# A Mamba block and a mixture of experts in one kernel: the second chunk's norm and convolution put ahead of the first scan, the first step sizes by a folded weight, new sequences on all engines

## The chip, the cores and the metric

The kernel runs on one core of one Trainium2 chip. The metric is the device time of one execution in microseconds: the median of 3 runs of the kernel before is 425.64 us (425.05 to 427.16).

## What is computed

Four sequences of 512 tokens with 128 channels pass through two residual layers, all in fp32:

```
xz = layernorm(x) @ W_in                  # 128 -> 2 * 256; xs and z are its halves
xc = silu(conv4(xs) + conv_b)             # 4 taps over time, each channel by itself
dbl = xc @ W_x                            # 256 -> 64 + 16 + 16: dt's low rank, B, C
dt = softplus(dbl[:, :64] @ W_dt + b_dt)  # 64 -> 256
h[t] = exp(dt * A) * h[t-1] + dt * xc * B # 16 states for each of 256 channels, 512 steps of time
y = (sum over states of h * C + xc * D) * silu(z)
x = x + layernorm(y @ W_out)
x = x + layernorm(shared_ffn(n) + top2_of_8_experts(n)),  n = layernorm(x)   # swiglu, 128 -> 256 -> 128
```

## The kernel before, in words

**The scan.** The state recurrence is cut into 8 passes (`PASSES`): sequence 0 in two passes of 256 tokens with both halves of the channels, sequences 1 and 2 in one pass for each half with all 512 tokens, sequence 3 again in two passes of 256 tokens. A pass has 16 steps, one for each state, so there are 128 steps, numbered 0 to 127. In a step ScalarE (ACT) makes the decay `da = exp(dt * A)` (`decay`, L798), GpSimd (POOL) makes `dbx = u * B` for two steps at a time (`inject`, L1202 and L1208), VectorE (DVE) runs the recurrence along time (`scan`, L992) and multiplies with C (`weigh`, L1013 and L1016), and TensorE (PE) adds the result, turned, into `y_ps` (`add_states`, L615). `da` has three buffers and `dbx` and `hc` two, so ACT can be three steps ahead of DVE.

**What feeds it.** A chunk is what gets its inputs at once: chunks 0 and 1 are the two halves of sequence 0, chunks 2 to 4 the sequences 1 to 3 (`CHUNKS`). For a chunk k, `stats_a` (DVE) and `norm_a` (POOL) normalise x, PE turns it ("xn"), ACT keeps the rounded part `xnt_hi` and DVE the rest `xnt_lo`; PE does the four taps as matmuls with folded weights ("c0a" to "c1b"), ACT the silu into `xc`; PE makes `dbl`, ACT copies it out; PE makes dt's input ("dt0", "dt1"), and softplus is an Abs and a Relu, an Exp, an Ln (`log_of_exp`, L870) on ACT and two operations on POOL (`step_sizes`, L1245 and L1247; for chunk 0 on DVE in `first_steps`). B and C go to DRAM and come back repeated over all partitions: SyncE (SP) stores them (L557) and loads 10 pieces (`load_bc`, L536), of 256 or 512 KB for chunks 0 and 1.

**The feed-forward part.** Each block of tokens that is through the scan (`BLOCKS`, 6 of them) is normalised, routed, and goes through 9 feed-forward nets: PE makes gates and ups (L623), ACT the silu (L812), DVE the product (L1026), PE "down" (L691), ACT the weighting (L830), POOL the sum (L1219). Its weights arrive as raw fp32 by two loads of 1152 KB, `gate_t` and `up_t` (L541), into the same place (`ffn_raw`, the ring); 8 "split" steps on ACT (`ffn_hi`, L842) and 8 on POOL (`ffn_lo`, L1296) cut them in two parts. Splits 0 to 3 need `gate_t`, splits 4 to 7 need `up_t`, and `up_t` is asked for only when POOL has done splits 0 to 3:

```
if (i := ACT_TICKS.at("split", g)) is not None:
    hi, lo, raw = split_piece(i)
    act.wait_ge(ld_ffn[2 * i // SPLITS], 16)
    high(hi, raw).then_inc(ffn_w_hi, 1)
if SP_TICKS.at("up_w", g) is not None:
    sp.wait_ge(ffn_w_ready, SPLITS // 2)
    load_ffn(1)
```

**What sets the order.** Every engine runs one sequence, in order. Step m of the scan stands at tick 32 m (`weigh` 16 later), and `PE_TABLE`, `ACT_TABLE`, `DVE_TABLE`, `POOL_TABLE` and `SP_TABLE` give the tick of every other piece of work; between two ticks nothing is reordered. `BANK_OF_TURN` gives the PSUM bank of each of PE's results. An ACT function of another table set than the last one (Exp; Silu; Ln) needs a table load first, which the build puts in; before there are 88 of them.

Of the kernel before, what the change touches and what calls it, by code (L numbers as in the profile page):

```python
# [57 lines left out]
    "c0a": (-190, -7, 385, 1441, 2369),
    "c1a": (-180, -6, 417, 1505, 2531),
    "gate0": (-5, -4, 481, 1633, 2657),  # L60
    "dbl": (-170, -2, 578, 1634, 2659),
    "dt0": (-160, -1, 641, 1697, 2691),
    "c0b": (-1000, -1000, 386, 1442, 2401),
    "c1b": (-1000, -1000, 449, 1537, 2593),
    "y": (482, 1121, 1569, 2113, 2625, 3045, 3585, 4068),
    "out": (545, 1154, 2146, 3141, 3713, 4071),
# [14 lines left out]
    "down": (867, 993, 1089, 1153, 1185, 1218, 1249, 1282, 1284, 1667, 1858, 1921, 1922, 1985, 2018, 2209, 2210,  # L81
             2211, 2660, 2817, 2881, 3010, 3137, 3170, 3234, 3298, 3329, 3427, 3490, 3586, 3681, 3746, 3778, 3844,
             3905, 4001, 4067, 4074, 4075, 4076, 4080, 4086, 4088, 4091, 4092, 4097, 4102, 4105, 4108, 4111, 4113,
             4115, 4117, 4118),
# [28 lines left out]
DVE_TABLE = {
    "stats_a": (-210, -3, -1, 849, 1682),
    "xn": (-200, -2, 401, 1361, 2385),
    "y": (529, 1073, 1553, 2081, 2577, 3106, 3585, 4083),
    "stats_b": (593, 1217, 2241, 3234, 3761, 4086),
    "stats_c": (673, 1297, 2353, 3298, 3810, 4088),
    "x2": (769, 1345, 2449, 3377, 3953, 4091),
    "sort": (801, 1362, 2497, 3426, 4002, 4093),  # L120
    "sum": (850, 1425, 2545, 3490, 4033, 4095),
# [1259 lines left out]
```

## Time and profile before

| | |
|---|---|
| median of 3 runs | 425.64 us |
| the profiled execution, its own time | 428.69 us |
| its span, from the first to the last instruction | 426.9 us |
| busy in the span: PE, DVE, ACT, POOL | 347.5, 336.0, 343.9, 288.9 us |
| mean granted TensorE clock | 0.91 of full speed |

A profile shows one execution. A row of a timeline gives the start, the time that it took, the engine, the line in the code, the operation with what it writes and reads, and in brackets how long the engine had been idle and what it then waited for. "Releaser" is the instruction that ended an idle time. Busy time is counted per engine. SPq is SP's issuing of transfers; how long a transfer then takes to land is a column of its own view. PE's records overlap in time: an fp32 matmul makes two of them.

### The profile page before, as it was taken

What the parts mean: (1) busy time and instruction counts of PE and PEld (TensorE: products, weight loads), DVE (VectorE), ACT (ScalarE), POOL (GpSimd) and SP (SyncE); (2) the same over time, 40 slices, a digit from 0 to 9 for tenths busy, and PEclk for the clock granted to TensorE, in tenths of its full rate; (3) what the DMA queues carried; (4) which work ended last, traced back from release to release, by engine and by line L of the source; (5) the groups of instructions that cost most, each with busy time, mean ns of one, the idle gap of its engine ahead of it and who ended that gap; (6) DMA issues with size and microseconds to landing.
All of it is one profiled execution on the core that took longest, in us unless ns stands there. A gap on an engine that the chain in (4) does not pass through costs nothing.

```text
span 426.9 us, 6897 instructions
## 1 busy us (share of the span) xinstructions
PE 347.5 (81%) x2236; PEld 295.6 (69%) x2236; DVE 336.0 (79%) x672; ACT 343.9 (81%) x614; POOL 288.9 (68%) x322
## 2 busy tenths in 40 slices
PE   6447569776789798798767897799999999999992
PEld 6345348366778676587655666688877887899992
DVE  4164998899889979999999967887889899954331
ACT  4648946998999859999938799898989999966642
POOL 4045996979768866896896636857975568456533
PEclk9859558956999979899989999899999999999997
DMA  6295880194600000984000049510000000000000
GB/s 189 52 296 194 272 318 11 48 343 167 237 2 2 2 12 8 305 321 164 2 0 12 1 129 393 195 78 2 0 22 6 2 2 0 2 27 0 8 6 14
DMA packets 16212, 41.01 MB, mean 96 GB/s; under 512 B 1616, under 2 KB 10960, under 8 KB 13488
## 3 DMA queue, kind: packets, MB, share of 16 engines
q1 hardware_dynamic: 16176, 40.57, 27.4%
q8 instruction: 18, 0.29, 0.3%
q14 instruction: 18, 0.15, 0.1%
HBM read 39.25 MB, written 1.31 MB: 95 GB/s over the span
## 4 chain that ended last, share of the span: by engine, by line
ACT 47%; PE 21%; issue 12%; POOL 10%; DVE 8%; DMA 1%; POOLq 0%; SPq 0%; ACTq 0%; DVEq 0%
PE shared L623 12%; ACT da L798 11%; ACT L798 8%; ACT L812 6%; ACT ring L812 5%; ACT ffn_one L830 4%; PE shared L691 4%; DVE da L992 4%; POOL dbx L1208 3%; PE y_ps L615 2%; POOL ffn_sum L1219 1%; ACT L870 1%; POOL ffn_lo L1296 1%; ACT u L853 1%; DMA ring<-w_in 1%
## 5 line engine op out<-in xcount | busy, mean ns | idle before, releaser
L992 DVE TENSOR_TENSOR_SCAN da<-da,dbx 128x256 f32<-128x256 f32 (+1 forms) x128 | 118.8, 951 | 7.1 <-ACT da L798 4.4
L798 ACT ACTIVATE da<-dt,a_neg 128x256 f32<-128x256 f32 (+1 forms) x192 | 96.9, 542 | 21.7 <-DVE hc L1013 13.7
L615 PE MATMUL y_ps<-ident,hc 128*128 128x128 f32 x512 | 84.7, 298 | 34.4 <-DVE hc L1016 17.2
L615 PEld LDWEIGHTS y_ps<-ident,hc 128*128 128x128 f32 x512 | 63.5, 151 | 52.4 <-DVE hc L1016 23.8
L1202 POOL TENSOR_TENSOR dbx<-u,bc 128x1024 f32<-128x1024 f32 x32 | 75.7, 2371 | 29.0 <-DVE da L992 29.0
L1208 POOL TENSOR_TENSOR dbx<-u,bc 128x1024 f32<-128x1024 f32 x31 | 73.5, 2373 | 21.7 <-DVE da L992 21.3
L623 PE MATMUL shared<-x2t_hi,ffn_hi 128*128 128x256 f32 (+1 forms) x216 | 79.4, 368 | 9.7 <-ACT ring L812 7.7
L691 PE MATMUL shared<-down_sb,ring 128*128 128x128 f32 x576 | 75.7, 282 | 6.5 <-ACT ring L812 3.2
L691 PEld LDWEIGHTS shared<-down_sb,ring 128*128 128x128 f32 x576 | 70.4, 195 | 12.0 <-issue 6.9
L623 PE MATMUL shared<-x2t_lo,ffn_hi 128*128 128x256 f32 (+1 forms) x216 | 70.7, 327 | 0.0
L623 PE MATMUL shared<-x2t_hi,ffn_lo 128*128 128x256 f32 (+1 forms) x216 | 70.6, 327 | 0.0
L1026 DVE TENSOR_TENSOR ring<-ring,shared 128x512 f32<-128x512 f32 x72 | 49.0, 680 | 27.0 <-PE shared L623 25.7
L1219 POOL TENSOR_TENSOR ffn_sum<-ffn_sum,ffn_one 128x256 f32<-128x256 f32 (+1 forms) x48 | 44.0, 917 | 26.5 <-ACT ffn_one L830 25.8
L623 PEld LDWEIGHTS shared<-x2t_hi,ffn_hi 128*128 128x128 f32 x216 | 42.9, 198 | 18.7 <-ACT ring L812 12.0
L1013 DVE TENSOR_TENSOR hc<-da,bc 128x512 f32<-128x512 f32 x64 | 44.0, 688 | 6.9 <-PE y_ps L615 5.3
L798 ACT ACT_TABLE_LOAD x37 | 47.5, 1283 | 0.7
L830 ACT ACTIVATE ffn_one<-shared,comb 128x128 f32<-128x128 f32 x128 | 37.7, 368 | 12.4 <-PE shared L691 11.9
L812 ACT ACTIVATE ring<-shared 128x512 f32<-128x512 f32 x72 | 41.4, 596 | 6.8 <-PE shared L623 5.4
L1016 DVE TENSOR_TENSOR hc<-da,bc 128x512 f32<-128x512 f32 x64 | 43.7, 683 | 1.6 <-PE y_ps L615 0.9
L623 PEld LDWEIGHTS shared<-x2t_hi,ffn_lo 128*128 128x128 f32 x216 | 42.6, 197 | 3.2
L992 DVE TENSOR_TENSOR_SCAN da<-da,carry,dbx 128x256 f32<-128x256 f32 x64 | 44.5, 741 | 0.3 <-ACT da L798 0.3
L623 PEld LDWEIGHTS shared<-x2t_lo,ffn_hi 128*128 128x128 f32 x216 | 42.9, 199 | 1.1
(139 smaller groups left out, 514.6 us busy)
## 6 DMA issues: line engine op xcount, KB each, us to landing
bc<-bc_scratch SPq DMA_DIRECT2D x18, 1024.0 KB, 7.4
bc<-bc_scratch SPq DMA_DIRECT2D x24, 512.0 KB, 7.8
bc<-bc_scratch SPq DMA_DIRECT2D x8, 256.0 KB, 5.5
ring<-gate_t SPq DMA_DIRECT2D x1, 1152.0 KB, 12.2
down_sb<-down_t SPq DMA_DIRECT2D x1, 1152.0 KB, 12.0
ring<-up_t SPq DMA_DIRECT2D x1, 1152.0 KB, 7.9
x<-x_in SPq DMA_DIRECT2D x3, 256.0 KB, 4.4
ring<-conv_t SPq DMA_DIRECT2D x1, 512.0 KB, 4.6
```

The costliest lines, as they stand in the source:

```text
L615: final = nc.tensor.matmul(y_ps[:, i * P:(i + 1) * P], hc[:, m % 2, i * P:(i + 1) * P], ident[:], is_transpose=True, start=False, stop=(n ...
L623: final = nc.tensor.matmul(dst, w, v, start=(start and i == 0 and j == 0), stop=(stop and i == len(pairs) - 1 and j == 2))
L691: final = nc.tensor.matmul(ps[:, i * P:(i + 1) * P], ring[:, v % UNIT_RING, at:at + P], down_sb[:, e, k, :], start=(k == 0), stop=(k == 1))
L798: final = nc.scalar.activation(da[m % DA_RING][:, i * size:(i + 1) * size], dt[:, rot(s, c), pass_tokens(p)], ACT.Exp, scale=a_neg[:, c, n ...
L812: nc.scalar.activation(ring[:, v % UNIT_RING, 0:n], at("g", b, q)[:, 0:n], ACT.Silu).then_inc(free_of("g", b, q), 1)
L830: final = nc.scalar.activation(ffn_one[:, j % 2, t, :], ps[:, i * P:(i + 1) * P], ACT.Copy, scale=comb[:, b % 2, t, e - 1:e])
L992: final = nc.vector.tensor_tensor_scan(da[m % DA_RING][:, cols_i], da[m % DA_RING][:, cols_i], dbx[:, m // 2 % 2, m % 2, cols_i], carry[:, ...
L1013: nc.vector.tensor_tensor(hc[:, m % 2, :], da[m % DA_RING][:], bc[:, 1, n, :], ALU.mult).then_inc(hc_ready, 1)
L1026: nc.vector.tensor_tensor(unit, unit, at("u", b, q)[:, 0:unit_cols(b)], ALU.mult).then_inc(free_of("u", b, q), 1)
L1202: nc.gpsimd.tensor_tensor(dbx[:, m // 2 % 2], u[:, r:r + 1, :].to_broadcast([P, 2, TOKENS]), bc[:, 0, n:n + 2, :], ALU.mult).then_inc(dbx_ ...
L1208: nc.gpsimd.tensor_tensor(dbx[:, m // 2 % 2, :, 0:2 * size].rearrange("p n (c t) -> p n c t", c=HALVES), u[:, rot(s, 0):rot(s, 0) + HALVES ...
L1219: nc.gpsimd.tensor_tensor(ffn_sum[:, b % 2, tl], ffn_sum[:, b % 2, tl], ffn_one[:, (N_EXPERTS * b + e - 1) % 2, tl], ALU.add).then_inc(ffn ...
```

## The change

Six things change.

1. **Start of chunk 0.** ACT takes `xnt_hi` first, then the taps, then the gate weights. DVE makes half of the tap products, then `xnt_lo`, then the other half; the rest of `split_w_in` becomes `first_rest`, later.
2. **Folded weight.** A new input `w_xt` (64 x 256) and a matmul give `w_fold = W_x[:, :64] @ W_dt` on the device, which lives in `yd` until that is needed; dt of chunk 0 then comes from `xc` by 4 matmuls with 128 rows of weights in place of 2 with 64 that read the copied `dbl`.
3. **Chunk 1 earlier.** Its statistics, norm, turning and convolution stand ahead of step 0 on DVE, POOL and PE; its `xnt_hi` is copied by DVE in `first_steps` in place of ACT.
4. **Loads.** `w_dt` and `w_xt` come ahead of `w_x`.
5. **Sequences.** All tables and `BANK_OF_TURN` are new. On ACT the table loads go from 88 to 66, by pass from 4, 8, 12, 10, 8, 12, 12, 14 to 4, 6, 10, 4, 10, 8, 8, 8, with 5 before step 0 and 3 after step 127 in both.
6. **End.** Behind step 127 PE has 64 "down" matmuls in place of 72 and 156 of gates and ups in place of 192; behind the router's matmuls of the last block 36 in place of 52, and 108 in place of 120.

```diff
-    "xn": (-200, -8, -3, 962, 1793),
+    "xn": (-200, -150, 65, 514, 1635),
...
-    "split": (257, 289, 290, 321, 513, 514, 545, 546),
+    "split": (193, 257, 258, 289, 385, 450, 545, 674),
...
+        w_fold = yd[:, :, 0:D_INNER]
+        w_xt_sb = yd[0:DT_RANK, 0, D_INNER:]
...
+            sp.dma_start(w_dt_sb[:], w_dt).then_inc(ld_w_dt, 16)
+            sp.dma_start(w_xt_sb, w_xt).then_inc(ld_w_xt, 16)
             sp.dma_start(w_x_sb[:], w_x).then_inc(ld_w_x, 16)
-            sp.dma_start(w_dt_sb[:], w_dt).then_inc(ld_w_dt, 16)
...
+            def fold():
+
+                pe.wait_ge(ld_w_dt, 16)
+                pe.wait_ge(ld_w_xt, 16)
+                for h in range(HALVES):
+                    final = nc.tensor.matmul(y_ps[:, h * D_INNER:(h + 1) * D_INNER], w_xt_sb[:, h * P:(h + 1) * P],
+                                             w_dt_sb[:], start=True, stop=True)
+                final.then_inc(folded, 1)
+
             def step_inputs(k, i):
+                n = len(chunk_tiles(k)) * P
                 if k == 0:
-                    pe.wait_ge(ld_w_dt, 16)
+                    pe.wait_ge(fold_ready, 1)
+                    ps = take("dt", k, i)
+                    for c in range(HALVES):
+                        for h in range(HALVES):
+                            final = nc.tensor.matmul(ps[:, c * n:(c + 1) * n], w_fold[:, h, c * P:(c + 1) * P],
+                                                     xc[:, h, chunk_cols(k)], start=(h == 0), stop=(h == 1))
+                    final.then_inc(full_of("dt", k, i), 1)
+                    return
...
-            act.wait_ge(ld_w_in, 16)
-            high(gate_w_hi[:], w_in_raw[:, D_INNER:]).then_inc(w_in_hi, 1)
-            for i in range(2):
-                act.wait_ge(taps_raw, i + 1)
-                high(tap_hi[:, 2 * i:2 * i + 2], tap_raw[:, 2 * i:2 * i + 2]).then_inc(w_in_hi, 1)
...
+            def split_w_in():
+                for i in range(2):
+                    act.wait_ge(taps_raw, i + 1)
+                    high(tap_hi[:, 2 * i:2 * i + 2], tap_raw[:, 2 * i:2 * i + 2]).then_inc(w_in_hi, 1)
+                act.wait_ge(ld_w_in, 16)
+                high(gate_w_hi[:], w_in_raw[:, D_INNER:]).then_inc(w_in_hi, 1)
...
+            def first_rest():
+                dve.wait_ge(w_in_hi, 3)
+                low(gate_w_lo[:], w_in_raw[:, D_INNER:], gate_w_hi[:]).then_inc(w_in_ready, 1)
...
+                dve.wait_ge(folded, 1)
+                nc.vector.tensor_copy(w_fold, half_view(y_ps[:])).then_inc(fold_ready, 1)
...
                 final.then_inc(free_of("dt", 0, 0), 1)
+
+                wait_full(dve, "xn", 1)
+                t0, t1 = PAD + chunk_cols(1).start, PAD + chunk_cols(1).stop
+                nc.vector.tensor_copy(xnt_hi[:, t0:t1], at("xn", 1)[:, 0:t1 - t0]).then_inc(xnt_hi_ready, 1)
+                turned_low(1)
```

DVE ahead of step 0, before. The rows of `first_steps` are the first four, then come the statistics of chunk 1, its `xnt_lo`, the statistics of chunk 2, and the scan of step 0:

```order
L1098 TENSOR_SCALAR dt<-shared,col_sb 128x256 x2
L1104 TENSOR_TENSOR dt<-dt,u 128x2x256
L1107 TENSOR_TENSOR u<-dt,xc 128x2x256
L1112 TENSOR_TENSOR dbx<-u,bc 128x512 x2
L972 BN_STATS bn_a<-x 128x6 x2
L975 BN_AGGR mv_a<-bn_a 128x2 x2
L1030 TENSOR_TENSOR xnt_lo<-shared,xnt_hi 128x256
L972 BN_STATS bn_a<-x 128x6 x4
L975 BN_AGGR mv_a<-bn_a 128x2 x4
L992 SCALAR_TENSOR_TENSOR da<-da,dbx 128x256 x2
```

And now, with the fold's copy as its third row:

```order
L1008 BN_STATS bn_a<-x 128x6 x2
L1011 BN_AGGR mv_a<-bn_a 128x2 x2
...
L1145 COPY yd<-y_ps 128x2x256
L1153 TENSOR_SCALAR dt<-shared,col_sb 128x256 x2
L1159 CAST xnt_hi<-shared 128x256
L1066 TENSOR_TENSOR xnt_lo<-shared,xnt_hi 128x256
L1164 TENSOR_TENSOR dt<-dt,u 128x2x256
L1167 TENSOR_TENSOR u<-dt,xc 128x2x256
L1172 TENSOR_TENSOR dbx<-u,bc 128x512 x2
L1008 BN_STATS bn_a<-x 128x6 x4
L1011 BN_AGGR mv_a<-bn_a 128x2 x4
L1028 SCALAR_TENSOR_TENSOR da<-da,dbx 128x256 x2
```

All of chunk 1's work stands ahead of chunk 0's first product; the statistics of chunk 2 alone are left between it and the scan.

ACT from step 9 on, before (a step is two `da` rows here; `ffn_hi` is a split):

```order
L842 ACTIVATE ffn_hi<-ring 128x576
L798 ACTIVATE da<-dt,a_neg 128x256 x2
L842 ACTIVATE ffn_hi<-ring 128x576 x2
L798 ACTIVATE da<-dt,a_neg 128x256 x2
L842 ACTIVATE ffn_hi<-ring 128x576
L798 ACTIVATE da<-dt,a_neg 128x256 x12
L842 ACTIVATE ffn_hi<-ring 128x576 x2
```

And now, from step 7 on:

```order
L872 ACTIVATE ffn_hi<-ring 128x576
L828 ACTIVATE da<-dt,a_neg 128x256 x4
L872 ACTIVATE ffn_hi<-ring 128x576 x2
L828 ACTIVATE da<-dt,a_neg 128x256 x2
L872 ACTIVATE ffn_hi<-ring 128x576
L828 ACTIVATE da<-dt,a_neg 128x256 x6
L872 ACTIVATE ffn_hi<-ring 128x576
L828 ACTIVATE da<-dt,a_neg 128x256 x4
L898 ACTIVATE u<-u 128x2x256
L900 ACT_TABLE_LOAD
L900 ACTIVATE u<-u 128x2x256
```

Split 4, the first that needs `up_t`, stood behind the decay of step 16 and stands now behind that of step 12; the Exp and Ln of chunk 1 stood behind step 5 and stand now behind step 14.

## Rows read from the trace of the kernel before

**Rows 1.** Windows: busy us of each engine (instructions), granted clock, DMA share, GB/s.
```profile
core 0: us, PE busy (x) PEld busy (x) DVE busy (x) ACT busy (x) POOL busy (x), PEclk, DMA share, GB/s
0.00:28.88 28.88, 13.38 (x76) 11.46 (x77) 10.65 (x35) 14.01 (x25) 6.73 (x24) 0.82 0.58 169
28.88:67.96 39.08, 27.99 (x127) 21.46 (x126) 31.86 (x67) 25.93 (x51) 30.20 (x23) 0.65 0.72 238
67.96:373.81 305.85, 261.24 (x1669) 219.54 (x1668) 274.77 (x518) 276.00 (x473) 226.18 (x221) 0.94 0.24 86
373.81:426.90 53.09, 44.86 (x370) 43.16 (x368) 18.73 (x57) 27.94 (x67) 25.77 (x55) 0.95 0.03 11
```

**Rows 2.** Timeline from the first use of xc to the first scan.
```profile
13.78 1.10 PE L763 MATMUL shared<-xc,w_x_sb 128*96 128x256 f32 x4 [0.93 <-ACT xc L929]
...
15.65 1.10 PE L676 MATMUL shared<-dbl,w_dt_sb 64*128 64x256 f32 x4 [0.77 <-ACT dbl L947]
...
18.31 1.28 ACT L870 ACT_TABLE_LOAD   x1
19.60 0.63 ACT L870 ACTIVATE u<-u 128x512 f32<-128x512 f32 x1
...
21.78 1.29 DVE L1112 TENSOR_TENSOR dbx<-u,bc 128x512 f32<-128x512 f32 x2
...
26.93 0.38 ACT L842 ACTIVATE xnt_hi<-shared 128x256 fp32r<-128x256 f32 x1 [5.19 <-PE shared L629]
27.21 2.46 ACT L798 ACTIVATE da<-dt,a_neg 128x256 f32<-128x256 f32 x6
...
27.69 0.86 DVE L972 BATCH_NORM_STATS2 bn_a<-x 128x6 f32<-128x128 f32 x4
...
28.88 1.25 DVE L992 TENSOR_TENSOR_SCAN da<-da,dbx 128x256 f32<-128x256 f32 x2
```

**Rows 3.** Timeline of SP's issues: start, how long the issuing took.
```profile
17.04 10.35 SPq L536 DMA_DIRECT2D bc<-bc_scratch  x10
27.43 1.62 SPq L541 DMA_DIRECT2D ring<-gate_t  x1
...
36.72 0.32 SPq L557 DMA_DIRECT2D bc_scratch<-dbl  x1
40.46 10.33 SPq L536 DMA_DIRECT2D bc<-bc_scratch  x10
50.83 1.66 SPq L573 DMA_DIRECT2D down_sb<-down_t  x1
59.52 0.35 SPq L541 DMA_DIRECT2D ring<-up_t  x1
```

**Rows 4.** Transfers: KB each, median us from issue to landing.
```profile
ring<-gate_t SPq DMA_DIRECT2D x1, 1152.0 KB, 12.2
down_sb<-down_t SPq DMA_DIRECT2D x1, 1152.0 KB, 12.0
ring<-up_t SPq DMA_DIRECT2D x1, 1152.0 KB, 7.9
```

**Rows 5.** Windows around chunk 1's load of B and C (columns as in rows 1).
```profile
38.00:42.00 4.00, 2.55 (x20) 2.08 (x20) 2.37 (x6) 3.99 (x11) 0.38 (x1) 1.00 0.09 29
42.00:66.00 24.00, 15.26 (x51) 10.72 (x52) 23.29 (x48) 15.38 (x30) 21.92 (x14) 0.51 0.80 270
```

**Rows 6.** Timeline: POOL's pieces, step 13, the splits of up_t, step 16.
```profile
44.48 1.26 POOL L1245 TENSOR_TENSOR dt<-dt,u 128x512 f32<-128x512 f32 x1 [0.51 <-ACT u L870]
...
47.05 2.36 POOL L1208 TENSOR_TENSOR dbx<-u,bc 128x1024 f32<-128x1024 f32 x1
...
61.08 1.27 DVE L992 TENSOR_TENSOR_SCAN da<-da,dbx 128x256 f32<-128x256 f32 x2
...
67.43 1.26 ACT L842 ACTIVATE ffn_hi<-ring 128x576 fp32r<-128x576 f32 x2 [3.32 <-DMA ring<-up_t]
...
67.96 1.39 DVE L992 TENSOR_TENSOR_SCAN da<-da,carry,dbx 128x256 f32<-128x256 f32 x2
```

**Rows 7.** Timeline: the first router matmul of the last block.
```profile
390.49 0.17 PE L729 MATMUL shared<-router_hi,x2t_hi 128*128 128x8 f32 x1
```

More of the change, by code:

```diff
@@ L56 @@
 PE_TABLE = {
-    "xn": (-200, -8, -3, 962, 1793),
[L58 to L66, printed above, removed]
[14 rows of a table removed]
[L81 to L84, printed above, removed]
+    "gate0": (-2, -1, 385, 1537, 2786),
@@ new lines @@
+    "dbl": (-170, 1, 577, 1634, 2593),
+    "dt0": (-160, 2, 609, 1665, 2753),
+    "xn": (-200, -150, 65, 514, 1635),
+    "c0a": (-190, -140, 193, 1031, 2020),
+    "c0b": (-1000, -1000, 194, 1057, 2113),
+    "c1a": (-180, -130, 195, 1378, 2497),
+    "c1b": (-1000, -1000, 225, 1442, 2530),
+    "y": (481, 1025, 1636, 2017, 2689, 3042, 3586, 4067),
+    "out": (513, 1027, 2019, 3044, 3618, 4069),
[14 rows of a table added]
+    "down": (865, 866, 929, 931, 993, 1026, 1089, 1122, 1185, 1346, 1441, 1444, 1697, 1921, 1953, 2018, 2049, 2305,
+             2369, 2435, 2625, 2850, 2946, 3009, 3169, 3171, 3299, 3364, 3393, 3554, 3617, 3619, 3681, 3750, 3846,
+             3905, 3970, 4033, 4068, 4074, 4075, 4077, 4079, 4081, 4082, 4096, 4097, 4099, 4102, 4106, 4107, 4108,
+             4109, 4110),
@@ L111 @@
-    "norm_f": (1505, 2498, 3492, 4074, 4097, 4111),
+    "conv0": (-190, 65, 641, 1665, 2659),
+    "gate0": (66, 67, 643, 1667, 3011),
+    "dbl": (-180, 129, 673, 1761, 2721),
+    "abs0": (-170, 130, 738, 1825, 2849),
+    "xn": (-200, -1000, 161, 646, 1793),
+    "split": (193, 257, 258, 289, 385, 450, 545, 674),
+    "log": (-160, 449, 930, 1953, 2945),
+    "y": (609, 1090, 1762, 2081, 2786, 3138, 3681, 4069),
+    "conv1": (-1000, -1000, 642, 1666, 2660),
+    "norm_b": (644, 1124, 2177, 3203, 3746, 4072),
@@ L112 @@
+    "norm_f": (2242, 2625, 3874, 4079, 4097, 4103),
 }
 DVE_TABLE = {
[L114 to L121, printed above, removed]
[5 rows of a table removed]
-    "stats_f": (1393, 2354, 3425, 4082, 4098, 4107),
+    "stats_a": (-210, -190, -1, 257, 1042),
@@ L128 @@
+    "xn": (-200, -1000, 145, 657, 1937),
+    "y": (513, 1041, 1537, 2034, 2577, 3073, 3585, 4083),
+    "stats_b": (577, 1073, 2097, 3137, 3697, 4086),
+    "stats_c": (658, 1122, 2177, 3201, 3745, 4090),
+    "x2": (721, 1185, 2257, 3249, 3809, 4092),
+    "sort": (753, 1217, 2321, 3313, 3889, 4093),
+    "sum": (833, 1409, 2353, 3521, 3986, 4099),
[5 rows of a table added]
+    "stats_f": (1441, 2465, 3698, 4084, 4095, 4105),
+    "first_rest": (-180,),
     "first_u": (-100,),
@@ L142 @@
[L142 to L147 removed]
+    "norm_a": (-1000, -100, 65, 385, 1411),
@@ new lines @@
+    "split": (257, 258, 260, 261, 513, 577, 642, 769),
+    "router": (259,),
+    "dt0": (-1000, 449, 961, 1985, 3009),
+    "rstd_b": (641, 1153, 2177, 3201, 3716, 4039),
+    "add_b": (643, 1156, 2179, 3202, 3777, 4041),
+    "norm_c": (705, 1157, 2241, 3265, 3781, 4043),
+    "dif": (770, 1410, 2305, 3330, 3905, 4046),
+    "gap": (833, 1412, 2369, 3586, 4033, 4051),
+    "comb": (897, 1473, 2433, 3587, 4035, 4052),
+    "add": (-1000, 1025, 1089, 1090, 1154, 1155, 1281, 1345, 1409, -1000, 1537, 1665, 1921, 2049, 2178, 2242, 2243,
+            2434, -1000, 2561, 2945, 3073, 3137, 3329, 3393, 3521, 3585, -1000, 3713, 3714, 3715, 3778, 3780, 3906,
+            4034, 4036, -1000, 4038, 4040, 4042, 4044, 4045, 4047, 4048, 4049, -1000, 4053, 4054, 4056, 4057, 4058,
+            4059, 4060, 4061),
@@ L300, with build @@
 TURN = bank_turns()
-def build(nc, x_in, cols, w_in, conv_t, w_x, w_dt, w_out, router_t, bias_r, gate_t, up_t, down_t,
+def build(nc, x_in, cols, w_in, conv_t, w_x, w_xt, w_dt, w_out, router_t, bias_r, gate_t, up_t, down_t,
           bc_scratch, out):
@@ L1076, in first_norm, with turned_low, first_split, tap_product @@
                 final.then_inc(first_xn, 1)
-            def split_w_in():
+            def turned_low(k):
+                t0, n = PAD + CHUNKS[k][1] * P, len(chunk_tiles(k)) * P
+                dve.wait_ge(xnt_hi_ready, k + 1)
+                low(xnt_lo[:, t0:t0 + n], at("xn", k)[:, 0:n], xnt_hi[:, t0:t0 + n]).then_inc(free_of("xn", k), 1)
+            def first_split():
                 dve.wait_ge(ld_w_in, 16)
                 dve.wait_ge(ld_conv, 16)
-                for i in range(2):
+                def tap_product(i):
                     taps = slice(2 * i, 2 * i + 2)
```

115 lines of the change are left out of this document (53 added, 62 removed), and 49 rows, old and new, of tables (ACT_TABLE, DVE_TABLE, PE_TABLE).

## The prediction

> **What bounds the kernel now.** I read the span in four stretches first [rows 1], cut at the scan of step 0 (28.88 us), at that of step 16 (67.96) and at the end of step 127 (373.81). The reader is to see that each has its own limit. In the start no engine is half busy: it is a chain of waits. In pass 0 DVE is busy 31.86 of 39.08 us. From step 16 to step 127 DVE is busy 274.77 of 305.85 us and ACT 276.00: both nearly full, and DVE is idle for 31.1 us. Behind step 127 PE is busy 44.86 of 53.09 us, DVE 18.73. So the time goes down only if step 0 comes sooner, if DVE's idle time in the passes shrinks, or if less is left for PE at the end. Next I read the timeline of the start [rows 2]: ACT is ready for the first decay at about 21.7 us but stands 5.19 us, since its sequence asks for `xnt_hi` of chunk 1 first; the decays start at 27.21 and the scan at 28.88. Last I read SP's issues and their landings [rows 3, 4], because the change moves what waits for them.
>
> **The start.** DVE puts `xnt_lo` ahead of one 128x512 operation less, and two such take 1.29 us [rows 2], so the first convolution starts some 0.6 us sooner. The fold itself I cost at nothing. Its matmul stands in PE's wait for `xc`, its copy on DVE in a wait too. Before, the way from the first use of `xc` to dt ran from 13.78 to 16.75 us, 2.97 us, with four records in 1.10 us each time [rows 2]. Now it is the second half of `dbl` (0.55) and eight records (2.2), with a hand-off 2.8 to 3.0. If the cover were gone it would cost the fold's four records, 1.1 us. Chunk 1's norm and convolution lie under ACT's Exp, table load and Ln. So DVE ends its two `dbx` at 23.07 - 0.6 = 22.5 us, does the statistics of chunk 2 (0.86 and about 0.4) and scans step 0 at about 23.8 us in place of 28.88: **5.1 us sooner**. This is not the term that decides, as the next part shows.
>
> **Pass 0.** A step takes DVE about 2 us when nothing stops it, so step 12 would start near 50 us; before, step 13 was at 61.08 [rows 6]. But ACT's splits are moved towards the front, and what they wait for is not. Splits 4 to 7 wait for `up_t`. It landed at 59.52 + 7.9 = 67.4 us [rows 3, 4]; before, ACT asked for it behind step 16 and still stood 3.32 us [rows 6]. Now it asks behind the decay of step 12, at about 47 us. When can `up_t` land? `gate_t` is issued right behind the ten loads of chunk 0, at 26.8, and lands 12.2 us later, at 39.0. Chunk 1's store of B and C is issued at about 30.5 in place of 36.72, but the store of 36.72 ended only when SP issued its loads at 40.46, with the DMA at 0.09 of its share from 38 to 42 [rows 3, 5]: it stood behind the last of `gate_t`. So it ends at about 39.5 again, and the ten loads start only 1.0 us sooner. Behind them come 4096 + 1152 + 1152 KB = 6.55 MB, and from 42 to 66 us the DMA moved 24 x 270 GB/s = 6.5 MB [rows 5]: it is full. That `up_t` is asked for at 51.5 in place of 59.5 puts it into a queue that is busy anyway. I take 67.4 - 1.0 = **66.4 us** for its landing. Ends: 63.1 if the queue, asked sooner, has no hole at its end and moves a tenth more than that mean (41 us + 6.55 MB / 297 GB/s), 67.4 if nothing shifts.
>
> By rows, the queue is served in order. The Trainium skill (DMA: Bandwidth & Descriptors, Queues, rings and completion order) says that the descriptors on each DMA engine are consumed in ring order, with a copy split over up to 16 rings that finish independently; with that the held store of 36.72 agrees. The same section says that completion is not in order per issuing engine; what a store that gets ahead would do is a rival below.
>
> From the landing on, things run one behind the other, as their order on ACT shows: split (0.65), decays of steps 13 and 14 (1.65, six halves take 2.46), Exp (0.63), table load (1.28), Ln (0.63), so Ln ends 4.9 us after the landing. Then POOL's two operations of chunk 1 (1.26 each) and its `dbx` (2.36) [rows 2, 6]. Step 16 is scanned 10.1 us after the landing, at **76.5 us**, in place of 67.96: **+8.5 us**, with 5.2 to 9.5 for the two ends. The start's gain is in it, and lost. Who waits: DVE, done with step 12 at about 52 us, stands until 68.
>
> **Passes 1 to 7.** DVE's work is the same to within a microsecond: 112 steps and nearly as many products and statistics. ACT loses 22 table loads, each 1.28 us [rows 2]: 28 us of its 276. As ACT is as full as DVE before [rows 1], part of DVE's 31.1 idle us must come from decays and silus that are late behind a load, directly or through PE. How much, no row of before shows. Bounds: nothing (they come from PE and from the chains of norms, which the change only reorders) and -20 us (the sum of the loads, as far as idle time is there to take). I take **-8 us**, a quarter of the idle time, nearer to nothing, since a wait for another engine often takes the place of one that goes.
>
> The load of 18.31 ends at 19.59 and Ln starts at 19.60 [rows 2]: nothing lies between them. The Trainium skill (ScalarE: Activation LUTs, What ACT_TABLE_LOAD costs) puts a drain of about 1380 ns on top of 1283 ns, so that 22 switches would be worth 59 us of ACT; the trace does not show the drain, and the sum goes by the trace.
>
> **The end.** Behind step 127 PE has 8 down matmuls and 36 of gates and ups fewer. From the router's matmuls (390.49) [rows 7] on, 16 downs and 12 others fewer, which is 32 and 12 records; 370 records took 44.86 us there [rows 1], 0.12 each, so 5.3 us. Ahead of it the chain of norms from step 127 to the router (390.49 - 373.81 = 16.7 us) sets the pace, and what is fewer there gives next to nothing: 0.2 us. Together **-5.5 us**; bounds -4 (a silu or a product, not PE, sets the pace of the last nets) and -7 (that chain shortens by what PE no longer puts in its way). The cover: the work that is gone from here is done in the passes, beside DVE, where PE was busy 261 of 306 us.
>
> **The sum.** +8.5 - 8.0 - 5.5 = -5.0 us. The profiled execution, 428.69 us (span 426.9), becomes 423.7; it stands 3.05 us above the median of the runs, 425.64. So I expect **420.6 us**. A measurement of this kernel can tell about 0.5%, 2.1 us, from no change.
>
> **Rivals.**
>
> *The stall is paid and the passes give nothing back* (slower). Place: steps 13 to 16, then no shorter passes. Price: +8.5 + 0 - 5 (the end at the middle of its bounds) = +3.5 us, 429.1 us. It decides when the passes give less than about 1.5 us. For it: DVE's work does not shrink, and DVE, not ACT, ends most steps. Against: 22 loads leave an engine that is 90% busy.
>
> *Half is given back* (no change): +8.5 - 4 - 5 = -0.5 us, 425.1 us. The change does then what it says at the start, and its own split undoes it.
>
> *The store gets ahead of `gate_t`*: small as it is (32 rows of 256 values), it need not stand behind the last of 1152 KB. Then chunk 1's loads start at about 32.5 and the queue has no hole from 38 to 42; `up_t` lands 7 us sooner still, at 59.4, step 16 is at 69.5 (+1.5), and the sum is +1.5 - 8 - 5.5 = -12 us, 413.6 us. Against: the store of 36.72 did wait.
>
> *No stall at all*: if `up_t` were there at 50 us, step 16 would be near 62 (-6), in all -19.5, 406.1 us. Against: 12 MB would have to come in 33 us, 360 GB/s, where the fullest stretch had 270.
>
> **How the numbers follow.** My forecast (414 to 423.5 us) 0.43, the slower rival 0.21, no change 0.17, the store ahead 0.12, no stall 0.07. Faster by over 0.5%: 0.43 + 0.12 + 0.07 = 0.62; within 0.5%: 0.17; slower by over 0.5%: 0.21. The range leaves out the last rival and the far end of the slower one: 409 to 429 us.
>
> **What would show it.** In the profile after: the scan of step 0 at 23 to 25 us; ACT idle for over 10 us in front of the fifth `ffn_hi`, released by `up_t`, which lands at 63 to 67; the scan of step 16 at 73 to 77; DVE idle 20 to 27 us from there to step 127 in place of 31.1; from the end of step 127 to the end of the span 46 to 49 us in place of 53.1. I am wrong if `up_t` lands before 60 us, if ACT does not stand in front of split 4, or if DVE's idle time in the passes is 31 us or more in spite of 66 table loads.

## The result, and the profile after

The changed kernel takes 413.68 us, the median of 4 runs (412.51 to 415.8), against 426.4 us (425.05 to 427.32) for the kernel before (the three runs given above and a fourth): a ratio of 0.971, 95% interval 0.9656 to 0.9763. A repeat in another series gave 416.34 us (413.58 to 418.55), 0.9758, 0.9721 to 0.9795. The profiled execution took 412.51 us by itself, its span is 410.7 us and its granted clock 0.925. It is the fastest of its runs, while the one profiled before (428.69 us) is slower than all four of its own: single spans here carry some 2 us either way, so sizes below are also given by medians or from a second profile.

The same four windows as in [rows 1], cut at the scan of step 0, at that of step 16 and at the end of step 127:

```profile
core 0: us, PE busy (x) PEld busy (x) DVE busy (x) ACT busy (x) POOL busy (x), PEclk, DMA share, GB/s
0.00:23.75 23.75, 18.09 (x120) 16.43 (x121) 11.64 (x37) 14.53 (x26) 7.35 (x25) 1.00 0.53 152
23.75:74.25 50.50, 24.95 (x110) 19.22 (x110) 33.16 (x76) 27.13 (x54) 32.77 (x31) 0.68 0.64 211
74.25:366.19 291.94, 258.24 (x1708) 220.92 (x1706) 272.12 (x510) 249.13 (x453) 223.80 (x219) 0.96 0.24 90
366.19:410.70 44.51, 36.51 (x310) 36.08 (x310) 17.33 (x55) 24.68 (x62) 24.23 (x49) 0.96 0.04 13
```

Read beside [rows 1], the start and pass 0 together end 6.29 us later (74.25 for 67.96), steps 16 to 127 take 13.9 us less (291.94 for 305.85), and the end takes 8.6 us less (44.51 for 53.09). In the third window DVE is idle for 19.8 us where it was for 31.1, with 2.6 us less work; ACT has lost 26.9 us of work, and is idle for 42.8 us where it was for 29.9. In the second one DVE works 33 us and stands 17.

Where it stands, by ACT's, DVE's and POOL's timelines:

```profile
64.30 0.68 ACT L872 ACTIVATE ffn_hi<-ring 128x576 fp32r<-128x576 f32 x1 [15.16 <-DMA ring<-up_t]
64.89 1.65 ACT L828 ACTIVATE da<-dt,a_neg 128x256 f32<-128x256 f32 x4
66.48 0.61 ACT L898 ACTIVATE u<-u 128x512 f32<-128x512 f32 x1
67.11 1.28 ACT L900 ACT_TABLE_LOAD   x1
68.41 0.63 ACT L900 ACTIVATE u<-u 128x512 f32<-128x512 f32 x1
```
```profile
53.59 0.68 DVE L1052 TENSOR_TENSOR hc<-da,bc 128x512 f32<-128x512 f32 x1
65.78 1.28 DVE L1028 TENSOR_TENSOR_SCAN da<-da,dbx 128x256 f32<-128x256 f32 x2 [11.50 <-ACT da L828]
...
74.25 1.40 DVE L1028 TENSOR_TENSOR_SCAN da<-da,carry,dbx 128x256 f32<-128x256 f32 x2 [0.35 <-issue]
```
```profile
69.11 1.27 POOL L1301 TENSOR_TENSOR dt<-dt,u 128x512 f32<-128x512 f32 x1 [12.74 <-ACT u L900]
70.47 1.26 POOL L1303 TENSOR_TENSOR u<-dt,xc 128x512 f32<-128x512 f32 x1
71.81 2.35 POOL L1264 TENSOR_TENSOR dbx<-u,bc 128x1024 f32<-128x1024 f32 x1
```

One transfer stops three engines. ACT stands 15.16 us in front of split 4; behind that split stand the decay of step 13, for which DVE waits 11.50 us, and the Exp and Ln of chunk 1, for which POOL waits 12.74 us. From the split on, the chain is the one that was forecast, down to the length: 64.30 to 74.25.

SP's issues, beside [rows 3]:

```profile
27.77 1.29 SPq L549 DMA_DIRECT2D ring<-gate_t  x1
...
30.90 0.44 SPq L566 DMA_DIRECT2D bc_scratch<-dbl  x1
39.09 9.95 SPq L544 DMA_DIRECT2D bc<-bc_scratch  x10
49.08 2.15 SPq L582 DMA_DIRECT2D down_sb<-down_t  x1
51.28 0.53 SPq L549 DMA_DIRECT2D ring<-up_t  x1
```

The store is issued at 30.90 in place of 36.72, and the loads that wait for it start at 39.09 in place of 40.46: 5.8 us sooner became 1.4. In both traces they start 0.8 us behind the landing of `gate_t` (39.6 us before; 27.77 + 10.5 = 38.3 us now). `up_t`, issued 8.2 us sooner than before, lands 3.1 us sooner, at 64.3.

In the end, the first router matmul of the last block is now

```profile
380.69 0.27 PE L754 MATMUL shared<-router_hi,x2t_hi 128*128 128x8 f32 x1
...
398.22 4.63 PE L716 MATMUL shared<-down_sb,ring 128*128 128x128 f32 x40
```

so it comes 14.5 us after step 127 (16.7 before [rows 1, 7]), and PE's last matmul ends at 402.85, 22.2 us behind it, where a window of the trace before has 28.6 us.

### The profile page after: what moved, and what is told of

It is laid out like the page before. It is cut to its first block, busy times and chain, and to the rows that moved or that the text cites. A ratio compares the mean times of both kernels' runs of the same rounds, so it can differ in the third digit from the quotient of the medians.

```text
span 410.7 us, 6893 instructions
## 1 busy us (share of the span) xinstructions
PE 337.8 (82%) x2244; PEld 292.7 (71%) x2244; DVE 334.3 (81%) x674; ACT 315.5 (77%) x591; POOL 288.1 (70%) x322
## 4 chain that ended last, share of the span: by engine, by line
PE 23%; POOL 19%; DVE 17%; ACT 15%; issue 11%; DMA 7%; SPq 6%; POOLq 0%; DVEq 0%; ACTq 0%
PE shared L632 12%; DVE da L1028 10%; POOL dbx L1258 6%; PE shared L716 5%; SPq L544 5%; DMA ring<-up_t 3%; POOL dbx L1264 3%; ACT da L828 3%; ACT L828 3%; PE y_ps L624 2%; DMA bc_scratch<-dbl 2%; PE shared L754 2%; DVE ring L1062 2%; POOL ffn_sum L1275 2%; DVE hc L1049 2%
## 5 line engine op out<-in xcount | busy, mean ns | idle before, releaser
L1264 POOL TENSOR_TENSOR dbx<-u,bc 128x1024 f32<-128x1024 f32 x31 | 73.3, 2368 | 22.2 <-DVE da L1028 12.5
L632 PE MATMUL shared<-x2t_hi,ffn_hi 128*128 128x256 f32 (+1 forms) x216 | 78.2, 362 | 8.9 <-ACT ring L842 4.3
L716 PE MATMUL shared<-down_sb,ring 128*128 128x128 f32 x576 | 72.6, 276 | 3.7 <-DVE ring L1062 2.1
L716 PEld LDWEIGHTS shared<-down_sb,ring 128*128 128x128 f32 x576 | 68.3, 192 | 6.7 <-issue 3.2
L632 PEld LDWEIGHTS shared<-x2t_hi,ffn_hi 128*128 128x128 f32 x216 | 42.8, 198 | 15.4 <-ACT ring L842 6.8
L632 PEld LDWEIGHTS shared<-x2t_hi,ffn_lo 128*128 128x128 f32 x216 | 42.8, 198 | 3.2
L828 ACT ACT_TABLE_LOAD x29 | 37.2, 1283 | 0.5
## 6 DMA issues: line engine op xcount, KB each, us to landing
ring<-gate_t SPq DMA_DIRECT2D x1, 1152.0 KB, 10.5
```

The costliest lines, as they stand in the source:

```text
L632: final = nc.tensor.matmul(dst, w, v, start=(start and i == 0 and j == 0), stop=(stop and i == len(pairs) - 1 and j == 2))
L716: final = nc.tensor.matmul(ps[:, i * P:(i + 1) * P], ring[:, v % UNIT_RING, at:at + P], down_sb[:, e, k, :], start=(k == 0), stop=(k == 1))
L828: final = nc.scalar.activation(da[m % DA_RING][:, i * size:(i + 1) * size], dt[:, rot(s, c), pass_tokens(p)], ACT.Exp, scale=a_neg[:, c, n ...
L1264: nc.gpsimd.tensor_tensor(dbx[:, m // 2 % 2, :, 0:2 * size].rearrange("p n (c t) -> p n c t", c=HALVES), u[:, rot(s, 0):rot(s, 0) + HALVES ...
```

## The experiments

Three things were to be explained: what the stall in pass 0 costs, what shortens the passes, and what the start and the end are worth. Below, "step 17" is the moment when the scan of step 17 is through and its product with C starts, and "17 to 127" the time from there to the same moment of step 127. They are 72.9 and 300.2 us before, 78.2 and 287.4 us after. Where a step is said to end below, this moment is meant; the expectations count steps 13, 16 and 17 mostly by the start of the scan, which is some 1.4 us sooner. Each series of runs had runs of the kernel before beside it (medians 426.4, 426.93, 426.75 and 426.53 us), and each ratio is to those of its own series.

### The stall for up_t

Four kernels ran in one series: the changed kernel again, with its splits 4 and 5 behind the decay of step 16 as in the kernel before, with `down_t` issued behind `up_t`, and with both.

```diff
-    "split": (193, 257, 258, 289, 385, 450, 545, 674),
+    "split": (193, 257, 258, 289, 513, 514, 545, 674),
```
```diff
-                        sp.dma_start(down_sb[:], down_t).then_inc(ld_down, 16)
...
+                    sp.dma_start(down_sb[:], down_t).then_inc(ld_down, 16)
```

The changed kernel again:

> The changed kernel once more, beside the three others on the same chip: 412 to 416 us, with ACT's wait for up_t at 14 to 16 us and step 16 at 74 to 75 us. If its passes 1 to 7 take 290 to 294 us again, their gain over the kernel before (305.85) is no chance of one profile.

The splits late:

> The changed kernel with one line of ACT's table different: splits 4 and 5, the first two that need up_t, at the ticks 513 and 514 (behind step 16) where the kernel before had them, in place of 385 and 450. Theory A (ACT's 15 us wait for up_t in front of step 13 is paid in full, since DVE bounds the passes behind it): step 13 at 54 us in place of 65.8, step 16 near 61 us in place of 74.3, step 17 at 66 to 67 in place of 76.3 (the wait for up_t is then behind step 16), and the end 7 to 10 us sooner than in the changed kernel, about 405 us. Rival B (the passes behind it have other waits that swallow it): step 17 sooner by the same 9 to 10 us, but the end by 3 us or less, 411 us or more.

`down_t` behind `up_t`:

> The changed kernel with the load of down_t issued behind that of up_t instead of ahead of it. Theory A (the queue serves in order and is full, so 1152 KB less ahead of up_t are about 4 us): up_t lands near 60 us in place of 64.2, step 16 at about 70 us in place of 74.3, the end 3 to 4.5 us sooner, about 410 us. Rival B (as above): the same up to step 16, the end sooner by 1 us or less. Rival C (the queue isn't what holds up_t): up_t lands at 63 us or later and nothing moves.

Both:

> Both edits together. Theory A: step 17 at 62 to 64 us in place of 76.3, the end 10 to 13 us sooner than in the changed kernel, 401 to 404 us. Rival B: 3 to 4 us sooner, 410 us. If splits and queue are independent, the sum of the two single gains less what step 16 can't start before (its dt and dbx, near 61 us).

| | time, us | ratio to before | up_t's split, idle before it | step 17 | 17 to 127 |
|---|---|---|---|---|---|
| changed kernel again | 416.34 | 0.9758 (0.9721 to 0.9795) | 66.47, 17.45 | 80.3 | 288.0 |
| splits late | 407.71 | 0.9522 (0.9485 to 0.956) | 65.30, 6.05 | 68.8 | 291.9 |
| down_t last | 413.0 | 0.9674 (0.9636 to 0.9712) | 62.48, 13.52 | 76.4 | 291.1 |
| both | 401.15 | 0.9414 (0.9378 to 0.945) | 62.33, 3.09 | 65.9 | 288.3 |

The row that decides, from ACT's timeline with both edits:

```profile
57.57 1.67 ACT L828 ACTIVATE da<-dt,a_neg 128x256 f32<-128x256 f32 x4
62.33 1.26 ACT L872 ACTIVATE ffn_hi<-ring 128x576 fp32r<-128x576 f32 x2 [3.09 <-DMA ring<-up_t]
```

The decays of pass 0 are now made before ACT stands, and chunk 1's Ln too. Step 17 comes 14.4 us sooner than in the changed kernel of the same series, and the time falls by 15.2 us: nothing of the stall was hidden, and nothing is given back later. Theory A holds; B and C fall. By the start of the scan step 17 came a little later than was expected of it, at 67.35 for 66 to 67 with the splits late and at 64.51 for 62 to 64 with both. `down_t` alone brings the landing 4 us forward (66.47 to 62.48), and step 17 by 3.9 us. The splits alone move step 16 to 63.9 just as both do, but then ACT stands 6 us and step 17 waits for its decay (68.8 against 65.9). In both single edits 17 to 127 took 3 to 4 us longer than in the other two; the last section comes to that. The profiled times of the two single edits are longer by as much.

The converse, the same move in the kernel before:

```diff
-    "split": (257, 289, 290, 321, 513, 514, 545, 546),
+    "split": (257, 289, 290, 321, 385, 450, 545, 546),
```

> The kernel before with one line of ACT's table different: splits 4 and 5 at ticks 385 and 450, where the changed kernel has them. Theory A (a decay that stands behind the wait for up_t in ACT's order stalls DVE, and nothing behind it makes that good): step 13 at 69 us in place of 61.1, ACT waits for up_t 7 to 8 us, step 17 at about 77 us in place of 71.5 and the end 4 to 6 us later, 430 to 432 us. Rival B (passes with other waits swallow it): the end within 1.5 us of before.

It took 431.71 us, a ratio of 1.0132 (1.0105 to 1.016), and ACT stood there as it does after:

```profile
66.05 0.68 ACT L842 ACTIVATE ffn_hi<-ring 128x576 fp32r<-128x576 f32 x1 [10.20 <-DMA ring<-up_t]
```

Step 17 ended at 77.6 for 72.9, and by medians the end followed by the same 5 us (431.71 for 426.75); the spans of the two profiles differ by 2.2 us only, since 17 to 127 took 297.7 us in this one. So one pair of numbers in a table costs the kernel before some 5 us, and the changed one, whose start is quicker, 8.6 by itself (416.34 to 407.71) and 11.9 where `down_t` is last too (413.0 to 401.15).

### What shortens the passes

First the table loads alone, put back into the changed kernel: at 11 steps, ACT runs a Silu of 128 x 1 into a spare tile ahead of the decay.

```diff
+                if m in EXTRA_SWITCHES:
+                    nc.scalar.activation(spare[:], half_neg[:, 0:1], ACT.Silu)
```

> The changed kernel with 22 table loads put back on ACT: in front of the decay of 11 steps (25, 35, 50, 55, 61, 85, 92, 99, 108, 117, 125, spread as the kernel before had its extra ones) a Silu of one column into a spare tile, so that a load to Silu's table and one back to Exp's stand there; the output stays the same. 22 x 1.28 + 11 x 0.2 = 30 us more on ACT. Theory L (the shorter passes come from the loads that are gone): steps 17 to 127 take 9 to 15 us more than in the changed kernel, near the 300 us of before, and the end comes 9 to 15 us later, 424 to 430 us. Rival S (they come from the new places of everything else, and ACT's time is cover that was there anyway): 0 to 4 us more, below 420 us.

Then the loads alone, taken out of both kernels. These two compute tanh in place of silu in some of the feed-forward nets, so their output is not the right one, and they serve for the time alone:

```diff
                 nc.scalar.activation(ring[:, v % UNIT_RING, 0:n], at("g", b, q)[:, 0:n],
-                                     ACT.Silu
+                                     ACT.Tanh if v in IN_EXP_SET else ACT.Silu
```

> The kernel before with 11 of its 22 pairs of activation-table switches taken out of the passes: the FFN silu of eleven bursts is computed as tanh, which is in the same table set as Exp, so 66 table loads stand instead of 88 (the output is then wrong in those units; the instructions keep their number, shape and place). Theory L (a load costs the passes nearly its whole 1.28 us on ACT, as loads_back showed in the other direction): step 17 to 127 takes 14 to 26 us less than the 300.2 us of the kernel before, step 17 itself ends at 72.9 +-0.5, the total is 403 to 413. Rival S (the new sequences of DVE and POOL give the gain, the loads little; loads_back was long only because its sequence has no room for them): 17 to 127 within 4 us of 300.2, total 422 to 427.

> The changed kernel with the same edit, eleven bursts with tanh in place of silu, 44 table loads instead of 66 (the output is wrong in those units). Theory L with ACT still setting the passes: 17 to 127 takes 14 to 26 us less than 287.4, total 388 to 400. Rival D (after the change DVE is the bound, 272.1 us busy of 291.9 in the passes, so that it can give back at most its idle 19.8 us, and some of this waits for PE and POOL): 3 to 9 us less, total 404 to 411. I hold D for likelier.

| | loads | time, us | ratio to before | 17 to 127 | end |
|---|---|---|---|---|---|
| before | 88 | 426.53 | 1 | 300.2 | 53.1 |
| before, 22 loads fewer | 66 | 416.91 | 0.9769 (0.9743 to 0.9794) | 289.0 | 53.1 |
| changed, 22 loads more | 88 | 440.08 | 1.0312 (1.0263 to 1.0361) | 316.4 | 44.2 |
| changed (the first series) | 66 | 413.68 | 0.971 (0.9656 to 0.9763) | 287.4 | 44.4 |
| changed, 22 loads fewer | 44 | 413.33 | 0.9697 (0.9667 to 0.9727) | 285.3 | 44.4 |

The windows of the passes in these three, each from the end of step 16's scan to that of step 127's, in the order before with fewer loads, changed with more, changed with fewer:

```profile
69.90:363.10 293.20, 254.91 (x1662) 217.11 (x1661) 272.43 (x515) 244.87 (x443) 222.95 (x220) 0.95 0.24 89
```
```profile
76.90:396.10 319.20, 273.24 (x1704) 233.42 (x1704) 271.48 (x509) 278.93 (x483) 222.06 (x218) 0.90 0.22 82
```
```profile
78.40:366.40 288.00, 256.30 (x1704) 221.63 (x1704) 270.02 (x509) 220.11 (x429) 221.85 (x218) 0.96 0.25 91
```

DVE's work is 270 to 272.5 us in all three; only its idle time differs. The sequences of before with 66 loads need 289.0 us, 11.2 less than with 88 (by medians of the whole, 9.6 less), and the changed kernel's sequences with their 66 need 287.4. So in the kernel before the loads by themselves are worth nearly as much as the whole gain of the passes, and Rival S falls as it was stated. (Single profiles spread: the sequences of before took 297.7 to 301.5 us from 17 to 127 in three, the changed ones 286.9 to 291.9 in eight.)

How the gain of the changed kernel divides is not shown by this. The edit takes out other loads than the change does, and pass by pass the two differ. From the first product with C of a pass to that of the next (of pass 7, to the product of step 127), in us:

| pass | 1 | 2 | 3 | 4 | 5 | 6 | 7 |
|---|---|---|---|---|---|---|---|
| before | 43.7 | 43.1 | 35.0 | 42.1 | 41.9 | 54.4 | 43.7 |
| before, 22 loads fewer | 41.5 | 39.6 | 35.0 | 42.6 | 40.9 | 52.3 | 40.6 |
| changed | 42.8 | 41.5 | 33.6 | 42.4 | 36.1 | 50.4 | 42.6 |

In passes 1, 2 and 7 the edit gains 8.7 us and the change 3.5; in pass 5 the edit gains 1.0 and the change 5.8. Before, DVE waits in pass 5 3.2 us for decays and 4.3 us for PE, and in the changed kernel only 0.7 us, for a decay; ACT has 10 loads in that stretch before, 9 with the edit and 8 in the changed kernel. What part of the 5.8 us is the loads and what part the new places of everything else, no run here separates.

Theory L holds in kind, but its number does not: it said 14 to 26 us, since it read 1.28 us for each load; the kernel before gave back 0.5 us for each. In the changed kernel 22 more loads cost 29.0 us in the passes, 1.3 for each, by one profile, and 24 to 26 us by medians, where 9 to 15 were expected; the granted clock is 0.90 there against 0.96, and PE is busy for 15 us more with the same records, so a part of it may be the slower clock. 22 fewer give 2.1 us, 0.1 for each, less than either theory said. What a load is worth in these runs is thus a matter of how much room the sequence has. With 22 loads more DVE waits like this:

```profile
DVE da L1032 <- ACT da L832: 11.5, 14, 2.9
DVE carry L1050 <- PE y_ps L626: 8.8, 2, 4.8
DVE ring L1066 <- PE shared L634: 5.3, 7, 1.7
```

(total us, times, longest), and in the changed kernel itself like this:

```profile
DVE da L1028 <- ACT da L828: 3.1, 7, 0.7
DVE bn_c L1008 <- POOL x L1369: 2.8, 4, 1.5
DVE ring L1062 <- PE shared L632: 2.2, 3, 1.5
```

The decay is still the first of them, but it is 3 us of 20, and four others are 1.9 to 2.8 us long. DVE is busy for 93% there, and nothing single is left to take. The 22 extra loads do not stand where the old ones did, so that run says what 22 loads cost in sequences without room for them, not what the change saved; the edit of the kernel before comes nearer to that.

The Trainium skill (ScalarE: Activation LUTs, What ACT_TABLE_LOAD costs) has a drain of about 1380 ns beside a load's 1283 ns, by which 22 loads would be up to 59 us. The dearest 22 loads of these runs cost 29.0 us, which leaves no place for it, and in ACT's timeline of after the load of 67.11 ends at 68.39, with the next function at 68.41.

### The start

Part 3 of the change alone, the norm, turning and convolution of chunk 1 ahead of step 0, in the kernel before:

```diff
-    "xn": (-200, -8, -3, 962, 1793),
+    "xn": (-200, -150, -3, 962, 1793),
...
-    "stats_a": (-210, -3, -1, 849, 1682),
+    "stats_a": (-210, -190, -1, 849, 1682),
...
-    "norm_a": (-1000, 62, 63, 962, 1729),
+    "norm_a": (-1000, -100, 63, 962, 1729),
```

> The kernel before with part 3 of the change alone: chunk 1's statistics, norm, turning and first convolution ahead of the first scan on DVE, POOL and PE (its xnt_hi still on ACT), all else as it was. Step 0 at 24.5 to 26 us in place of 28.88. Theory A: up_t lands within 2 us of 67.4 whatever step 0 does, so ACT's wait for it in front of the decay of step 17 grows from 3.3 us to 6 to 8, step 17 comes at most 2 us sooner, and the end 0 to 2.5 us sooner, 424 to 427 us. Rival (the start sets the end one for one): the end 3 to 4.5 us sooner, 422 to 423.5 us.

It took 425.77 us, 0.9986 (0.996 to 1.0011). The scan of step 0 stands at 24.21 for 28.88, and step 17 ends 4.7 us sooner (68.2), with `up_t` at 64.75. That step 17 would come at most 2 us sooner was wrong: `up_t`, asked for at 54.75 in place of 59.52, landed 2.7 us sooner, and step 17 came 3.5 us behind it, where it had come 5.5 us behind. Against the profile of before the span is 3.3 us shorter, but against the medians the time is only 1.0 us shorter, so at most a part of 4.7 us arrives.

The changed kernel without the fold, dt of chunk 0 from the copied `dbl`:

```diff
-                    pe.wait_ge(fold_ready, 1)
-                    ps = take("dt", k, i)
...
+                    pe.wait_ge(ld_w_dt, 16)
...
-                nc.vector.tensor_copy(w_fold, half_view(y_ps[:])).then_inc(fold_ready, 1)
```

> The changed kernel without the folded weight: dt of chunk 0 from the copied dbl and W_dt again, no load of w_xt, no fold and no copy of it. My step: the fold is worth nothing; step 0 is scanned at 23.2 to 24.3 us (23.75 in the changed kernel) and the end differs by less than 1.5 us. Rival: the fold is what brings step 0 forward, and step 0 comes 1 us or more later; even then theory A (step 13 waits for up_t) lets nothing of it reach the end.

It took 416.5 us, 0.976 (0.9734 to 0.9786), the same as the repeat of the changed kernel, and step 0 was scanned at 23.38 in place of 23.75. The fold gives nothing, and its records cost nearly nothing either.

### The store behind gate_t, and a better kernel

The store of chunk 1's B and C issued by ACT, on a queue of its own:

```diff
+                    if k == 1:
+                        wait_free(act, "dbl", k)
+                        act.dma_start(bc_scratch[CHUNKS[k][0], :, :, chunk_cols(k)].rearrange("a n t -> (a n) t"),
+                                      dbl[DT_RANK:, chunk_cols(k)]).then_inc(bc_stored, 16)
```

> The changed kernel with the store of chunk 1's B and C rows issued from ACT's DMA queue, right behind the copy that makes them, in place of from SP's, where it stood behind gate_t (with it the broadcast loads of chunk 1 get semaphores of their own). If the store on SP's queue was held until gate_t's bytes were through (issue 30.9, next loads 39.1 in the profile of after), it lands by 33, the loads of chunk 1 follow at once, up_t is issued some 5 us sooner and lands at 58 to 61 in place of 64.3; step 13 and step 16 end 4 to 7 us sooner, and the total is 407 to 411 against 413.7 to 416.3. If the loads were held by SP's own issuing or by the bandwidth that gate_t takes, whichever queue the store is on, up_t lands at 62.5 to 65 and the total is within 2 us of the changed kernel's.

It took 412.49 us, 0.9664 (0.9639 to 0.9689). The store's row among the transfers (KB, us to landing), and SP's issues:

```profile
bc_scratch<-dbl ACTq DMA_DIRECT2D x1, 32.0 KB, 6.8
```
```profile
36.62 10.31 SPq L551 DMA_DIRECT2D bc<-bc_scratch  x10
46.97 1.52 SPq L590 DMA_DIRECT2D down_sb<-down_t  x1
48.53 0.56 SPq L556 DMA_DIRECT2D ring<-up_t  x1
```

In after the same row reads 8.2 for SP's queue, with `gate_t` under way, and 1.5 for the store of chunk 0, with nothing in front of it:

```profile
bc_scratch<-dbl SPq DMA_DIRECT2D x1, 32.0 KB, 8.2
```
```profile
bc_scratch<-dbl SPq DMA_DIRECT2D x1, 32.0 KB, 1.5
```

So a place at the tail of `gate_t`'s queue is not what costs most: from a queue of its own, 1 us sooner issued, the store still took 6.8 us. What the queue decides is the last of it: the store lands 1.3 us ahead of `gate_t` here, and 0.8 us behind it in after. It got ahead of `gate_t` (36.62 against 37.95), but by little, and `up_t` was there at 61.97, 2.3 us sooner. By the time, that is within 2 us of the changed kernel's, as the second case of the expectation had it; by the landing it is a little better than that case and short of the first. In these runs, with `gate_t` under way, the store waited whichever queue it was on. That it got ahead from another queue says nothing of the order within one: the rule that the prediction cites from the Trainium skill (DMA: Bandwidth & Descriptors, Queues, rings and completion order), that completion is not in order per issuing engine, is shown by no run here: on SP's queue the store landed behind `gate_t` in both traces.

All of this together, with the Ln of chunk 1 and POOL's first product for it 64 and 32 ticks earlier:

```diff
-    "split": (193, 257, 258, 289, 385, 450, 545, 674),
-    "log": (-160, 449, 930, 1953, 2945),
+    "split": (193, 257, 258, 289, 513, 514, 545, 674),
+    "log": (-160, 385, 930, 1953, 2945),
...
-    "dt0": (-1000, 449, 961, 1985, 3009),
+    "dt0": (-1000, 417, 961, 1985, 3009),
```

> All that helped the start together: up_t's two splits behind step 13 (ticks 513 and 514), down_t issued behind up_t, the store of chunk 1 on ACT's queue, and ACT's Ln of chunk 1 and POOL's first dt product of it at ticks 385 and 417 in place of 449. Expected: no wait of ACT over 2 us for up_t, step 16 ends at 60 to 63 (late_and_down: 63.9), step 17 at 62 to 65, 17 to 127 288 to 292, tail 44.4; total 397 to 401 against 401.2 of late_and_down. If step 16 was held by the chain of Ln, da and dt of chunk 1 and not by up_t, the earlier Ln gives 2 to 3 us; if by DVE's own work in front of it, nothing.

Its splits stand behind the decay of step 16, at ticks 513 and 514, and not behind step 13 as the expectation has it. It took 402.41 us, 0.9444 (0.9415 to 0.9474), where 397 to 401 was expected, no better than the kernel with two edits. `up_t` landed at 60.49, but step 16 ended at 64.6, past the 60 to 63 expected, and POOL shows why:

```profile
53.74 1.27 POOL L1313 TENSOR_TENSOR dt<-dt,u 128x512 f32<-128x512 f32 x1
55.09 1.28 POOL L1315 TENSOR_TENSOR u<-dt,xc 128x512 f32<-128x512 f32 x1
56.33 4.65 POOL L1276 TENSOR_TENSOR dbx<-u,bc 128x1024 f32<-128x1024 f32 x2
```
```profile
58.78 1.28 DVE L1040 TENSOR_TENSOR_SCAN da<-da,dbx 128x256 f32<-128x256 f32 x2 [2.78 <-POOL dbx L1276]
```

The 2.5 us of chunk 1's products now stand in front of the `dbx` that steps 14 and 15 need, and DVE waits 2.78 us for that. The work was moved, not made less: POOL works without a gap from 53.74 to 60.98, and an earlier Ln gives step 16 nothing. The kernel with the two edits, 401.15 us, is the best of the study. One further execution of it took 803.78 us, for which no run here gives a reason.

## Why the prediction was right, and where it was wrong

The direction held, and of the mechanism the stall in pass 0; the sizes of the two gains, the passes and the end, did not. The measured gain by medians is 12.7 us and the forecast one was 5, so the time stands 7 us under the 420.6 that was forecast. By its steps:

- **The start.** Step 0 at 23.8 us: measured 23.75 (24.43 in the repeat), although `xc` was there only 0.3 us sooner (13.46 for 13.78) and not 0.6. The fold at nothing: confirmed by its removal.
- **Pass 0, +8.5 us.** Landing at 66.4 and a chain of 10.1 us behind it. Measured 64.3 and 9.95 in one profile, 66.5 and 9.9 in the repeat, so +6.3 and +8.5. The chain is right, and the landing within its ends of 63.1 and 67.4. That the stall is paid is shown in both directions, by 15.2 us taken out of the changed kernel and 5.0 us put into the one before. The reason for the held store was half right: on its own queue too it took 6.8 us with that transfer under way.
- **The passes, -8 us: mis-sized**, measured -13.9 (-13.2 in the repeat). The step that failed is the choice between the bounds. I took a quarter of DVE's 31.1 idle us, on the ground that a wait for another engine takes the place of one that goes. In fact 11.3 us of idle time went, over a third, and left 19.8 us, just under the 20 to 27 forecast. The edit of the kernel before puts 11.2 us on the loads by themselves there. The ground did not hold in pass 5, where most was gained (5.8 us): DVE's waits for PE (4.3 us) went together with all but 0.7 of the 3.2 us for decays. A further 2.6 us of DVE's own work went, which I had put at less than one.
- **The end, -5.5 us: mis-sized**, measured -8.6, outside its bounds of -4 and -7. Behind the router it was 6.4 for the 5.3 reckoned, with 45 records fewer for the 44. The greater miss is ahead of the router: I gave 0.2 us, since the chain of norms was to set the pace. Measured were 2.2 us, with 16 records fewer for PE. The window cut at the router shows that PE was busy nearly all of that time in the kernel before:

```profile
373.81:390.49 16.68, 16.46 (x139) 1.00 0.05 17
390.49:419.06 28.57, 28.40 (x234) 1.00 0.02 6
```

So by these rows PE was the bound there too, and what was fewer for it gave 0.14 us for each record on both sides of the router, a little over the 0.12 reckoned. No run takes records out of this stretch alone.
- **The rivals.** That the passes give nothing is refuted, and so is that half is given back. The store did not get ahead: its rival named 413.6 us, next to the 413.68 measured, but for a reason that did not occur. `up_t` landed at 64.3, not at 59.4.

Against the 12.7 us by medians (10.6 in the repeat) the account is: the loads -9.6, as the kernel before has them, the end -8.6, the stall and start together +6.3 to +8.5 by single profiles, which is -9.7 to -11.9. The sum comes out within the spread of the runs; that the loads gave as much at their places in the changed kernel is not shown.

## What to carry to other kernels

A sequence that waits sooner for a transfer does not get it that much sooner: before work is moved ahead, look up when the transfer lands, and what stands behind the waiting instruction on its engine. The same overhead, 22 table loads of 1.28 us on an engine beside another that is 90% busy, cost about its full time in sequences that had no room for it, gave back some 40% of it where the sequences were laid out with it, and under 10% once the other engine was busy for 93%. So its price has to be taken at the point where one stands, not as a constant, and two sums that agree are to be compared stretch by stretch before one is called the cause of the other. And before a chain is held to set the pace of a stretch, cut the window there and read how busy the engine is that the stretch could also be waiting for.
